# TensorE's loop over pairs of rows replaced by 64 rows written out one by one

### What does this kernel compute?

```python
x = x + conv(_ln_c(x), wq, wkv, height_rel, width_rel, w_out, b_out)   # x is (8, 256, 64, 64)
#   attn = einsum('bnqd,bnkd->bnqk', q * SCALE, k) + _pos_bias(q, height_rel, width_rel)
#   attn = softmax(where(mask, min, attn)); out = einsum('bnqk,bnkd->bnqd', attn, v)
#   out = einsum('bchw,oc->bohw', out, w_out) + b_out
t = _to_tokens(x)
t = t + ffn(_ln_t(t), U_i, V_i, b_i, U_f, ..., b_o)
#   step: i = sigmoid(xi + h @ V_i); g = tanh(xg + h @ V_c); o = sigmoid(xo + h @ V_o)
#         c_new = h * c + i * g; h_new = o * tanh(c_new)
```

### What was edited?

The function with the loop goes, and its call is replaced by a loop of the program that writes the kernel, so that all 64 rows stand in TensorE's instructions one after another, with row numbers that are constants.

```diff
-            def chain_rows():
-
-                for n in range(4):
-                    first_part((0, n))
-                    last_part((0, n))
-                first_part((0, 4))
-                with pe.Fori(2, ROWS // 2 - 2) as half:
-                    for n in range(2):
-                        last_part((half, n))
-                        first_part((half, n + 1))
-                for n in range(3):
-                    last_part((ROWS // 2 - 2, n))
-                    first_part((ROWS // 2 - 2, n + 1))
-                last_part((ROWS // 2 - 2, 3))
-
...
-            chain_rows()
+            for n in range(ROWS):
+                first_part((0, n))
+                last_part((0, n))
```

### Where does the old version spend its time?

How to read it: one execution, slowest core, us unless ns; L and a number is a source line. 1 busy time by engine, 2 the same in 40 slices (tenths; PEclk the granted TensorE clock), 3 DMA queues, 4 the chain that set the end, 5 groups by cost and what they waited for, 6 DMA issues and landing times.

```text
span 4408.6 us, 138629 instructions
## 1 busy us (share of the span) xinstructions
PE 4292.2 (97%) x52160; PEld 3384.1 (77%) x52160; DVE 2390.8 (54%) x4057; ACT 2669.9 (61%) x7799; POOL 1792.9 (41%) x1165
## 2 busy tenths in 40 slices
PE   7999999999999999999999998899999999999998
PEld 5676666666666666666666666799999999999997
DVE  4666666666666666666666666333333333333333
ACT  4776776677777677677767776344444444444443
POOL 3555555555455554555545554101222222222221
PEclk9999999999999999999999999999999999999999
DMA  5455555555555455555555554501022022021000
GB/s 161 135 140 130 138 138 131 138 133 138 136 134 142 130 138 136 134 134 137 138 130 138 137 133 115 176 0 76 0 114 114 0 114 100 14 114 75 39 38 39
DMA packets 737160, 485.98 MB, mean 110 GB/s; under 512 B 548842, under 2 KB 682730, under 8 KB 733036
## 3 DMA queue, kind: packets, MB, share of 16 engines
q1 hardware_dynamic: 736748, 479.46, 38.7%
HBM read 310.79 MB, written 168.57 MB: 109 GB/s over the span
## 4 chain that ended last, share of the span: by engine, by line
PE 96%; issue 2%; DVE 1%; ACT 0%; POOL 0%; SPq 0%; DMA 0%; ACTq 0%; DVEq 0%; POOLq 0%
PE ps L774 18%; PE ps L765 18%; PE ps L492 15%; PE ps L572 12%; PE ps L562 9%; PE ps L590 7%; PE ps L513 5%; PE ps L538 3%; PE ps L542 3%; PE ps L441 3%; PE ps L446 2%; PE ps L453 1%; ACT arena L861 0%; POOL arena L1254 0%; SPq L299 0%
## 5 line engine op out<-in xcount | busy, mean ns | idle before, releaser
L861 ACT ACTIVATE arena<-ps,arena 128x196 f32<-128x196 f32 x2048 | 841.4, 423 | 778.2 <-PE ps L572 583.2
L1254 POOL TENSOR_TENSOR arena<-arena 128x784 f32<-128x784 f32 x512 | 764.3, 1493 | 1261.4 <-DVE arena L1010 1258.4
L929 ACT ACTIVATE arena<-ps,gate_bias 128x128 f32<-128x128 f32 x1824 | 571.0, 364 | 863.6 <-PE ps L774 863.6
L774 PEld LDWEIGHTS ps<-arena 128*128 128x128 f32 x7296 | 862.3, 192 | 18.1 <-DVE arena L1157 1.8
L774 PE MATMUL ps<-arena 128*128 128x128 f32 x7296 | 863.8, 275 | 1.9 <-DVE arena L1157 1.6
L765 PE MATMUL ps<-arena 128*128 128x256 f32 x3648 | 839.6, 380 | 3.9 <-issue 3.9
L1004 DVE TENSOR_REDUCE arena<-ps 128x4 f32<-128x784 f32 x512 | 499.1, 975 | 483.4 <-PE ps L562 478.2
L765 PEld LDWEIGHTS ps<-arena 128*128 128x128 f32 x3648 | 671.4, 191 | 83.4 <-issue 4.3
L492 PE MATMUL ps<-arena 128*128 128x512 f32 x1536 | 724.5, 601 | 2.0 <-DVE arena L978 1.4
L851 ACT ACTIVATE arena<-arena 32x512 f32<-32x512 f32 x512 | 582.4, 1138 | 9.4
L1149 DVE TENSOR_TENSOR arena<-arena 128x256 f32<-128x256 f32 x304 | 129.3, 425 | 835.9 <-ACT arena L929 835.9
(11 more groups left out here) (70 smaller groups left out, 4230.3 us busy)
## 6 DMA issues: line engine op xcount, KB each, us to landing
arena<-v_scratch SPq DMA_DIRECT2D x1024, 98.0 KB
arena<-in_x SPq DMA_DIRECT2D x128, 512.0 KB, 4.1
arena<-k_scratch SPq DMA_DIRECT2D x256, 225.5 KB, 3.8
arena<-tn_scratch SPq DMA_DIRECT2D x9, 4096.0 KB, 21.4
k_scratch<-arena SPq DMA_DIRECT2D x64, 512.0 KB, 3.8
v_scratch<-arena SPq DMA_DIRECT2D x64, 512.0 KB, 5.1
t_scratch<-arena SPq DMA_DIRECT2D x256, 128.0 KB, 4.1
tn_scratch<-arena SPq DMA_DIRECT2D x256, 128.0 KB, 3.4
```

What stands on the lines that cost most here:

```text
L774: last = mm(ps[:, 3 * (r // 2 % 2) + k, lo:lo + COLS], w_h[:, k, kt, P * m:P * m + P], prev[:, kt, :], start=False, stop=(m == G - 1 and k ...
L861: last = copy(probs[u % BUFS][:, s, :], ps[:, S_BANK + s // 2, 256 * (s % 2):256 * (s % 2) + KEYS], ACT.Exp, bias=nmx[u % BUFS][:, s:s + 1 ...
L929: last = nc.scalar.activation(gate[k][:, COLS * m:COLS * m + COLS], ps[:, 3 * (r // 2 % 2) + k, COLS * (G * (r % 2) + m):COLS * (G * (r % ...
L1254: nc.gpsimd.tensor_tensor(probs[u % BUFS], probs[u % BUFS], rc[u % BUFS].unsqueeze(2).to_broadcast([P, HPG, KEYS]), ALU.mult)\
```

### How fast was the old version?

| what | value |
|---|---|
| median time of 3 runs | 4412.88 us (4400.94 to 4414.98) |
| profiled execution, its own time | 4410.34 us |
| profiled execution, span | 4408.6 us |
| granted TensorE clock, mean | 0.993 |
| PE busy | 4292.2 us, 97% |
| PE weight loads busy | 3384.1 us, 77% |
| ScalarE / VectorE / GpSimd busy | 61% / 54% / 41% |
| instructions in the profile | 138629 |
| instruction queues of the DMA (q8, q14) | 6.29 MB, 0.23 MB |

### What happened to the run time?

New time over old: 0.9903, so faster.

The rows written out took 4365.26 us (median of 6 runs, 4356.82 to 4370.8) against 4407.72 us before (6 runs in all, 4400.81 to 4415.46). The ratio is 0.9903 with a 95% interval of 0.9884 to 0.9921: the kernel became about 42 us faster. The profiled execution took 4365.64 us, with a span of 4363.9 us against 4408.6, 44.7 us less.

The account below looks back on a forecast made before the run. The prediction took TensorE as the bound, 96% of the chain that ended last; of the loop's 54.6 us loss (40 us of gaps, 14 or so of small losses) it took 52 off: 4412.9 - 52 = 4361 us, range 4352 to 4375.

Parts of the forecast that it names:

- TensorE alone sets the time of the rows: Looped rows, 300 to 2600 us: other engines never hold TensorE up; only issue waits before the scores, 40.0 us.
- the gaps belong to the turns, with entry and exit free: Rows 4 to 60: 27 loop turns carry the gaps before the seventh scores, 2.02 us altogether per turn; entry and exit none.
- straight code runs at 83.06 us for two rows throughout: Two rows written out before the loop took 83.06 us; 28 such pairs would take 2325.7 against the loop's 2380.3 us.
- The rival: Straight code stalls 2.5 us per pair of rows, 70 us, giving about 4428 us; slower by over 0.3% had chance 0.04.
- register arithmetic is part of what a turn costs: In the loop, the change removes the turns and the register arithmetic for semaphore values; a turn costs 2.02 us altogether.
- The other 14 us: Loop's loss beyond the 40 us of gaps: small losses spread through the iteration, about 14 us, which may partly stay.
- The size, 52 us off 4412.9: Whole kernel: 52 us comes off the 4412.9 us base, giving 4361 us; the gaps alone, 40 us, are the floor.
- the 54.6 that the prediction's sum had for the loop: Whole loop, 255.95 to 2636.24: 2380.3 us against 28 x 83.06 = 2325.7, so 54.6 us, all on the path.

### Why was the prediction right, and what it mis-sized?

The measured outcome, 42 us less (4365.3 against 4407.7 us), comes from 27 branches back that TensorE's stream no longer takes. Each led to code that had to be fetched again, and held TensorE's sequencer for some 4.0 us; matmuls already queued covered 2.4 us of it, and then TensorE's array stood idle for 1.46 us on average (39.4 us in 27 gaps) before the next scores. With the loop kept and only its branch announced ahead, so that the fetch could start early, the branch took 0.7 us at the median, the gaps vanished and the kernel took 4372.8 us against 4410.7. With the rows written out and 27 taken branches to a target two instructions back, none over 0.37 us, it took 4367.8 us. With rows 4 to 60 in a loop that runs once, which keeps some 70% of the register arithmetic and has no branch back, it took 4363.7 us. This agrees with what the Trainium skill says (Runtime: NRT & Kernel Launch, Instruction fetch mechanics): prefetching is purely sequential, and a taken branch to a target outside the engine's small instruction window stalls until the page has come by DMA.

Point by point:

- **That TensorE alone sets the time of the rows**, and that the others never hold it up: right. In the stretch from row 4 to row 60 PE is now busy for 2327.45 of 2327.45 us, and no other engine or DMA appears among its waits.
- **That the gaps belong to the turns, with entry and exit free**: right. All 27 went, and with four rows in a turn in place of two only 13 were left.
- **That straight code runs at 83.06 us for two rows throughout**: right, 28 x 83.06 = 2325.7 foreseen, 2327.45 us measured. The rival, that straight code has stalls of its own in being brought in, would have given 4428 us; no stall was listed in the stretch. Ahead of it there were two pieces of "issue" of 0.5 us each, at 166.7 and 210.1 us, and the two other kernels without far branches had 1.3 us each of such pieces in the stretch. So straight code wasn't wholly free of them, but they were far from the rival's 2.5 us for each pair of rows.
- **That register arithmetic is part of what a turn costs**: right, but it is a small part, about 5 of the 52.84 us. It showed in one place of a turn: in front of the first scores of rows 5, 7, ... 59 three register instructions stood among the semaphore waits. The time from the eighth scores to these was 5.05 us there and is 4.87 us with constants, 28 x 0.19 = 5.2 us in all. With the branch announced, where this arithmetic stays, it was still there.
- **The other 14 us, "small losses spread through the iteration"**: they were there, but not spread. Beside the 5.2 us just named, 1.9 us belong to the gaps: in an unbroken stream a group starts some 0.07 us before the one ahead has ended, and behind each of 27 gaps it doesn't. The other 6.3 us are a few intervals in which the same matmuls ran slower, less one in the kernel after: 41.3 + 5.2 + 6.3 = 52.8 us. PE's 10.23 us of additional busy time for the same matmuls are these 6.3, the 1.9, and 2.0 of the 5.2 us. After the three longest gaps (1.94, 1.96 and 1.98 us, in rows 38, 14 and 50) the way to the next scores took about 6.15 us in place of 4.58, 4.7 us in all. Two more such intervals stood in rows 17 and 42, and one, in row 16, is left in the kernel after. This is a matter of TensorE's clock. The two lines are a stretch after a gap of 1.96 us and the same stretch of another turn, after 1.36 us, in the kernel before; the column after POOL is the granted clock:

```profile
680.62:686.75 6.13, 6.13 (x65) 4.10 (x65) 2.86 (x4) 3.37 (x10) 1.20 (x1) 0.72 0.36 105
595.35:599.93 4.58, 4.58 (x66) 2.97 (x66) 2.30 (x4) 2.38 (x10) 0.38 (x1) 1.00 0.35 104
```

  A mean of 0.72 says that the clock was at its lower level, 1.2 GHz, for part of the stretch, and at 1.00 it is at 2.4 GHz. So the stretches behind some of the gaps cost 1.6 us beyond the gap's own length. Length alone doesn't say which: with four rows in a turn it happened after gaps of 1.61 and 1.86 us, and not after the two longest, 2.11 and 2.28 us. Nor does it take a gap: the intervals in rows 17, 42 and 16 had no idle time ahead of them or in them, and took 7.6 us in place of 5.9 at a mean clock of 0.78. What lowers the clock there stays open.
- **The size, 52 us off 4412.9, which gives 4361**: in the stretch it was 52.84 us, close to the 54.6 that the prediction's sum had for the loop and the 52 that it took off; in the time it was 42 us. The step that was mis-sized is that what the stretch gives arrives whole at the end. The base was off as well: 4412.9 was the median of three runs, and of six it is 4407.7. A gain 9.5 us too large and a base 5.2 us too high worked against each other, and the forecast missed the measured 4365.3 by only 4.3 us; that it came so near is in part luck. Where the profiled execution lost what the stretch gave is mainly the beginning of the kernel, which scatters. Rows 0 to 3 are the same instructions in all six profiled kernels, and yet the seventh scores of row 4 were reached at 255.95, 257.76, 258.35, 259.83, 260.90 and 262.42 us; the kernel before had the lowest of these and the kernel after the highest. The first values loaded came later in the latter. In its timeline:

```profile
76.84 0.65 PE L590 MATMUL ps<-arena 98*32 98x64 f32 x32 [4.32 <-DMA arena<-v_scratch]
77.42 1.95 PE L572 MATMUL ps<-arena 128*98 128x128 f32 x8
79.16 2.71 PE L513 MATMUL ps<-arena 128*128 128x256 f32 x8
```

  and in the timeline before:

```profile
74.99 0.65 PE L590 MATMUL ps<-arena 98*32 98x64 f32 x32 [2.59 <-DMA arena<-v_scratch]
75.57 1.08 PE L572 MATMUL ps<-arena 128*98 128x128 f32 x8
76.49 1.89 PE L513 MATMUL ps<-arena 128*128 128x256 f32 x8
```

  The wait was 1.7 us longer, and the groups behind it ran for 1.95 and 2.71 us in place of 1.08 and 1.89, at a granted clock of 0.66 from 76.84 to 81.80 us: 3.4 us in all. The other 3 us were lost in rows 2 and 3, with the two pieces of 0.5 us among them. Nothing here shows that the change causes this: each kernel was profiled in one execution, and the four values between belong to the other kernels tried, with the branch announced, a single lap, four rows in a turn and near branches.

### What carries over to other kernels?

When an engine is the bound and its waits list "issue" in front of one and the same line at even distances, look whether a loop's branch back stands there and how long the sequencer spent on it, and compare a turn with the same work written out elsewhere in the trace: the difference times the number of turns is what is to be had. Writing out isn't the only way. Announcing the branch took off 38 us at the cost of one instruction at the head of each turn, where the two kernels measured beside it that had no far branch took off 43 and 47; 13 branches back in place of 27 took off 16. How much of a branch's 4 us shows depends on the matmuls queued ahead of it, here 2.4 us. A gap may cost more than its length, since the clock was seen to fall behind five of the gaps of 1.6 to 2.0 us.

### What did the runs show that had not been expected?

- The gap of a turn was not of one size: from 0.92 to 1.98 us with two rows in a turn, though the work in front of it is the same each time. With four rows in a turn it was 1.27 to 2.28 us.
- Entering the loop and leaving it cost nothing in the kernel before, but with the announced branch the exit cost a gap of 2.04 us and about 4 us with the clock behind it.
- Now and then the interval from the fifth to the sixth scores of a row took 1.6 us longer with no idle time of PE before it: twice in the kernel before (rows 17 and 42), once in the kernel after (row 16), where the granted clock was 0.86 from 745 to 757 us. What brings the clock down there was not found.
